# Edge passes of a graph network: a ring of gathered tiles and coefficients inside one-hot matrices over 32 targets

### Which function is being tuned?

```python
x = _layernorm(x + _L0_gnn_ref(...))   # two GCN convolutions
x = _layernorm(x + _L1_gnn_ref(...))   # relational convolution, 8 relations
x = _layernorm(x + _L2_gnn_ref(...))   # mean of neighbours, gate
x = _layernorm(x + _L3_gnn_ref(...))   # three attention layers: 8, 8 and 1 heads

# _rgcn, in L1
hw = jnp.einsum('nd,rdo->rno', x, weight)
msg = hw.reshape(N_REL * num_nodes, -1)[edge_type * num_nodes + src]
msg = msg * norm[:, None]          # norm = 1 / edges of this relation into this target
out = jax.ops.segment_sum(msg, dst, num_segments=num_nodes)
out = out + x @ self_weight + bias

# _gat_layer, in L3
h = (x @ W).reshape(n, heads, -1)
e = jax.nn.leaky_relu(al_src[src] + al_dst[dst], NEG_SLOPE)
ex = jnp.exp(e - emax[dst])
alpha = ex / (den[dst] + 1e-16)    # den: segment_sum of ex over the targets
out = jax.ops.segment_sum(h[src] * alpha[:, :, None], dst, num_segments=n)
```

### What does the change do?

Tiles of the three passes no longer come by fours with a common window. A pass now has 782 tiles, one gather each, into a ring of 16 slots; windows are 32 targets wide (100 of them), and a tile that spans windows is visited once for each, so that there are 896 visits with padding, handled in batches of 4. GpSimd's loop is written out for all tiles: it loads the visit that frees a slot into a register and waits for it, gathers, and waits for the landing of the gather five before.

VectorE builds one matrix of 128 edges x 256 columns for a visit: 8 heads x 32 targets with the coefficients in it, or 8 relations x 32 targets with ones. TensorE multiplies its halves by the unscaled rows into two PSUM banks. Each attention head has a column of ones that gives the denominator. Of the product of all heads with all features, ScalarE copies the 8 blocks of equal head to SBUF when a window ends, and clears the banks. The transposed one-hot matrix is made by VectorE from target numbers that a DMA spreads over the partitions, without TensorE. Each finished matrix raises its semaphore by itself.

The relational pass gathers rows of x (128 words); its sums for each relation and window go to HBM. A new phase "finish" loads them for 25 blocks of 128 nodes, divides by the counts (GpSimd), transposes, multiplies by the 8 relation weights and the self weight, and normalizes. The dense products "rel" and "self" and the normalization behind the pass are gone. The lists for all this are prepared at the start.

```diff
--- before.py
+++ after.py
-B = 4
-GROUP = B * P
-GROUPS = -(-E // GROUP)
-V = GROUPS + WINDOWS - 1
...
+DW = 32
+PER_BLOCK = P // DW
+PW = WINDOWS * PER_BLOCK
+BATCH = 4
+ROW_SLOTS = 16
+V = -(-(TILES + PW) // ROW_SLOTS) * ROW_SLOTS
+NB = V // BATCH
+T_CHUNKS = -(-TILES // P)
...
+LANDED = 5
+MCOLS = 8 * DW
...
-PHASES = [("conv", "gcn1"), ("conv", "gcn2"), ("dense", "rel"), ("dense", "self"), ("pass", "norm"), ("conv", "mean"),
+PHASES = [("conv", "gcn1"), ("conv", "gcn2"), ("pass", "rel"), ("finish", "rel"), ("conv", "mean"),
...
-DENSE = {"rel": (1, R * D, R * D), "self": (1, D, 0), "h1": (1, ROW, HC), "h2": (HC // P, ROW, HC), "h3": (HC // P, D + 2, 0)}
+DENSE = {"h1": (1, PRODUCT, HROW), "h2": (HC // P, PRODUCT, HROW), "h3": (HC // P, D + 2, 0)}
...
+        def windows_of(eng, b):
+
+            packed = eng.value_load(step_pack[0:1, b:b + 1] if isinstance(b, int) else step_pack[0:1, bass.ds(b, 1)],
+                                    min_val=2 ** TILE_SHIFT, max_val=(TILES + ROW_SLOTS + 1) * 2 ** TILE_SHIFT)
+            found = [packed & (2 ** PASS_BITS - 1)]
+            for k in range(BATCH - 1):
+                found.append(found[-1] + ((packed >> (PASS_BITS + k)) & 1))
+            return [nc.s_assert_within(eng.snap(w), 0, PW - 1, skip_runtime_bounds_check_because="the packed list holds windows only")
+                    for w in found] + [packed >> TILE_SHIFT]
+
+        def slot_of(eng, w, place):
+
+            return nc.s_assert_within(eng.snap((place + 2 ** PASS_BITS - w) & (ROW_SLOTS - 1)), 0, ROW_SLOTS - 1,
+                                      skip_runtime_bounds_check_because="four bits")
...
+            def store_rows(q):
+                sp.wait_ge(sem("conv_done"), chunk_of("gcn2", q) + 1)
+                ws = chunk_windows(q)
+                sp.dma_start(x_table[ws[0] * P:(ws[-1] + 1) * P, :].rearrange("(w p) c -> p w c", p=P), x_cur[:, ws[0]:ws[-1] + 1, :]
+                             ).then_inc(sem("x_rows_stored"), 16)
...
+                    def store_sums(w, s, turn):
+                        sp.wait_ge(sem("window_out"), out_at + w + 1)
+                        sp.dma_start(rel_sums[bass.ds(w, 1), :, :].rearrange("w p c -> p (w c)"), sums_out[:, s, :]).then_inc(sem(f"sums_stored{s}"), 16)
...
+                    def load_targets(i, u):
+                        if later(i, 1):
+                            sp.wait_ge(sem("onehot_turned"), turned + i * 4 + u - 3)
+                        sp.dma_start(targets_f[:, u, :], visit_rows.rearrange("(b v) e -> b (v e)", v=BATCH)[bass.ds(i * 4 + u, 1), :]
+                                     .rearrange("b e -> (b e)").partition_broadcast(P)).then_inc(sem(f"targets_loaded{u}"), 16)
...
+                if kind == "finish":
+                    for j in range(WINDOWS):
+                        pool.wait_ge(sem("scale_made"), j + 1)
+                        part = sums_in[:, j % 3, :, 0:D]
+                        pool.tensor_tensor(part, part, rel_scale[:, j % 2, :].unsqueeze(2).to_broadcast([P, 2 * PER_BLOCK, D]), ALU.mult
+                                           ).then_inc(sem("sums_scaled"), 1)
...
-                def gather(n, k):
-                    s = k % 2
-                    if later(n, 2):
-
-                        if what == "att8":
-                            pool.wait_ge(sem("half_weighted"), half + n - 1)
-                        else:
-                            pool.wait_ge(sem("sum_ready"), summed + n - 1)
-                    pool.wait_ge(sem("index_staged"), staged + n + 1)
-                    pool.sem_inc(sem("gather_turn"), 1)
-                    for b in range(B):
-                        if b == B // 2 and what == "att8" and later(n, 2):
-
-                            pool.wait_ge(sem("rows_used"), used + n - 1)
-                            pool.sem_inc(sem("gather_turn"), 1)
-                        pool.indirect_dma_start(rows_g[:, s, b, 0:cols], None, table,
-                                                bass.IndirectOffsetOnAxis(ap=index_now[:, k, b:b + 1], axis=0)
-                                                ).then_inc(sem(f"gathered{s * B + b}"), 16)
-
-                loop_visits(pool, lambda: None, gather, lambda: None, steps=LONG_TURN)
+                summed = before(phase, "sum_ready")
+                landed = {k: before(phase, f"gathered{k}") for k in range(ROW_SLOTS)}
+
+                for t in range(TILES + LANDED):
+                    if t < TILES:
+                        if t >= ROW_SLOTS:
+
+                            end = pool.value_load(tile_end[0:1, t - ROW_SLOTS:t - ROW_SLOTS + 1], min_val=1, max_val=V)
+                            pool.wait_ge(sem("sum_ready"), end + summed if summed else end)
+                            pool.sem_inc(sem("slot_freed"), 1)
+                        pool.indirect_dma_start(slots[:, t % ROW_SLOTS, :], None, table,
+                                                bass.IndirectOffsetOnAxis(ap=tile_src[:, t:t + 1], axis=0)
+                                                ).then_inc(sem(f"gathered{t % ROW_SLOTS}"), 16)
+                    if t >= LANDED:
+                        k = (t - LANDED) % ROW_SLOTS
+                        pool.wait_ge(sem(f"gathered{k}"), landed[k] + ((t - LANDED) // ROW_SLOTS + 1) * 16)
+                        pool.sem_inc(sem("rows_ready"), 1)
+                pool.sem_inc(sem("rows_ready"), ROW_SLOTS)
...
+                    def evict(j, q):
+                        s, w = q % 2, j * PER_BLOCK + q
+                        end = act.value_load(window_end[0:1, bass.ds(w, 1)], min_val=1, max_val=V)
+                        act.wait_ge(sem("sum_ready"), end + summed if summed else end)
+                        if what == "rel":
+                            if q >= 2 or later(j, 1):
+                                act.wait_ge(sem(f"sums_stored{s}"), (j * 2 + q // 2) * 16)
+                            for x in range(2):
+                                last = act.activation(sums_out[:, s, x * cols:(x + 1) * cols], banks[:, 2 * s + x, 0:cols], ACT.Copy)
+                        else:
+                            for h in range(HEADS):
+                                k = h % 4
+                                last = act.activation(wide[q * DW:(q + 1) * DW, bass.ds(j, 1), h * HEAD:(h + 1) * HEAD],
+                                                      banks[k * DW:(k + 1) * DW, 2 * s + h // 4:2 * s + h // 4 + 1, k * HEAD:(k + 1) * HEAD], ACT.Copy)
+                        last.then_inc(sem("window_out"), 1)
+                        act.wait_ge(sem("window_out"), out_at + w + 1)
+                        for x in range(2):
+                            last = act.activation(banks[:, 2 * s + x, 0:cols], x_cur[:, 0:4, :].rearrange("p w c -> p (w c)")[:, 0:cols], ACT.Copy, scale=0.0)
+                        last.then_inc(sem("sums_free"), 1)
+
...
+                    def look_up(i, u):
+                        b = i * 4 + u
+                        s = u % 2
+                        found = windows_of(pe, b)
+                        if u >= 2 or later(i, 1):
+
+                            pe.wait_ge(sem("joined"), at["joined"] + b - 1)
+                        pe.wait_ge(sem("onehot_turned"), at["onehot_turned"] + b + 1)
+                        for k in range(BATCH):
+                            block_of = nc.s_assert_within(pe.snap(found[k] >> (PER_BLOCK.bit_length() - 1)), 0, WINDOWS - 1,
+                                                          skip_runtime_bounds_check_because="a window's block")
+                            last = pe.matmul(banks[:, 4 + s, k * 6 * HEADS:(k + 1) * 6 * HEADS], onehot_t[:, s, k * P:(k + 1) * P],
+                                             values[:, bass.ds(block_of, 1), :], start=True, stop=True)
                         last.then_inc(sem("looked_up"), 1)
...
+                    def sum_rows(i, u):
+                        b = i * 4 + u
+                        found = windows_of(pe, b)
+                        slots = [slot_of(pe, found[k], u * BATCH + k) for k in range(BATCH)]
+                        pairs = [[nc.s_assert_within(pe.snap(((found[k] & 1) << 1) + x), 0, 3, skip_runtime_bounds_check_because="two bits")
+                                  for x in range(2)] for k in range(BATCH)]
+                        free = [pe.snap(found[k] + (at["sums_free"] + 1)) for k in range(BATCH)]
+                        if what == "rel":
+
+                            pe.wait_ge(sem("rows_ready"), found[BATCH] + at["rows_ready"] if at["rows_ready"] else found[BATCH])
+                            pe.sem_inc(sem("rows_seen"), 1)
+                        for k in range(BATCH):
+                            pe.wait_ge(sem("weights_made"), at["weights_made"] + b * BATCH + k + 1)
+                            pe.wait_ge(sem("sums_free"), free[k])
+                            pe.sem_inc(sem("sum_begun"), 1)
+                            for x in range(2):
```

(167 more changed lines are left out.)

646 lines of the change are left out of this document (302 added, 344 removed).

### Where does the old version spend its time?

How to read it: one execution, slowest core, us unless ns; L and a number is a source line. 1 busy time by engine, 2 the same in 40 slices (tenths; PEclk the granted TensorE clock), 3 DMA queues, 4 the chain that set the end, 5 groups by cost and what they waited for, 6 DMA issues and landing times.

```text
span 5704.7 us, 102124 instructions
## 1 busy us (share of the span) xinstructions
PE 4276.7 (75%) x22444; PEld 3294.4 (58%) x22445; DVE 3864.6 (68%) x12325; ACT 2202.1 (39%) x7087; POOL 2774.4 (49%) x2704
## 2 busy tenths in 40 slices
PE   6555559987777777596888888875788888885688
PEld 3321118845555555484666666664666666664687
DVE  8979991235555555446777777774577777777698
ACT  8703550031111111034454545442455545553554
POOL 0000000027777777302777777760577777774343
PEclk9979999975555555597999999997899999998899
DMA  1001237621121111344777777760577777774233
GB/s 57 1 9 66 102 137 293 265 112 52 52 52 52 52 52 52 132 180 133 201 202 201 202 199 201 200 188 33 162 203 202 202 200 202 201 201 121 87 131 106
DMA packets 253089, 784.21 MB, mean 137 GB/s; under 512 B 59353, under 2 KB 99205, under 8 KB 240207
## 3 DMA queue, kind: packets, MB, share of 16 engines
q0 software_dynamic: 168960, 533.63, 34.2%
q1 hardware_dynamic: 84047, 249.50, 11.8%
HBM read 712.56 MB, written 70.38 MB: 137 GB/s over the span
## 4 chain that ended last, share of the span: by engine, by line
POOL 32%; issue 31%; PE 16%; DVE 13%; ACT 4%; DMA 3%; DVEq 1%; POOLq 0%; ACTq 0%; SPq 0%
POOL arena L603 32%; PE banks L931 7%; PE banks L1115 2%; DVE arena L1322 2%; PE banks L908 2%; DVE arena L1150 1%; DVE arena L1535 1%; DVE arena L1319 1%; DVE arena L1538 1%; DVE x_cur L1367 1%; ACT arena L652 1%; ACT arena L657 1%; PE banks L1009 1%; PE banks L847 1%; PE banks L1102 1%
## 5 line engine op out<-in xcount | busy, mean ns | idle before, releaser
L603 POOL DMA_INDIRECT arena<-att_table,index_now x1760 | 1763.8, 1002 | 630.8 <-issue 598.9
L603 POOL DMA_INDIRECT arena<-rel_table,index_now x880 | 838.9, 953 | 1498.5 <-DVEq L1565 1230.6
L1074 PE MATMUL banks<-arena 128*128 128x260 f32 x3520 | 1113.6, 398 | 445.4 <-DVE arena L1619 445.4
L759 ACT ACTIVATE arena<-arena 128x64 f32<-128x64 f32 x3520 | 888.5, 335 | 1044.2 <-DVE arena L1614 1044.2
L1075 PE MATMUL banks<-arena 128*128 128x260 f32 x3520 | 1067.4, 385 | 0.0
L1074 PEld LDWEIGHTS banks<-arena 128*128 128x128 f32 x3520 | 638.8, 191 | 626.6 <-DVE arena L1619 407.4
L1619 DVE TENSOR_TENSOR arena<-arena 128x512 f32<-128x512 f32 x1320 | 836.2, 688 | 15.0
L780 ACT ACTIVATE onehot_t<-banks 128x512 bf16<-128x512 f32 x666 | 397.8, 597 | 1121.2 <-PE banks L1039 994.4
L1077 PE MATMUL banks<-arena 128*128 128x128 f32 x1760 | 644.2, 477 | 228.1 <-DMA arena<-rel_table,index_now 225.7
L1075 PEld LDWEIGHTS banks<-arena 128*128 128x128 f32 x3520 | 674.8, 192 | 105.6
L1077 PEld LDWEIGHTS banks<-arena 128*128 128x128 f32 x1760 | 446.6, 318 | 406.9 <-DMA arena<-rel_table,index_now 405.5
(11 more groups left out here) (262 smaller groups left out, 5397.3 us busy)
## 6 DMA issues: line engine op xcount, KB each, us to landing
arena<-c_matrix SPq DMA_DIRECT2D x36, 3200.0 KB, 10.6
arena<-c_matrix SPq DMA_DIRECT2D x28, 1600.0 KB, 6.9
c_matrix<-arena SPq DMA_DIRECT2D x200, 200.0 KB, 1.9
arena<-att_table,index_now POOLq DMA_INDIRECT x1760, 3.8
arena<-rel_table,index_now POOLq DMA_INDIRECT x880, 2.5
rel_table<-arena SPq DMA_DIRECT2D x26, 512.0 KB, 2.6
att_table<-arena SPq DMA_DIRECT2D x52, 256.0 KB, 2.0
arena<-target_rows SPq DMA_DIRECT2D x50, 64.0 KB, 2.9
```

What stands on the lines that cost most here:

```text
L603: pool.indirect_dma_start(rows_g[:, s, b, 0:cols], None, table, bass.IndirectOffsetOnAxis(ap=index_now[:, k, b:b + 1], axis=0)).then_inc(s ...
L759: last = act.activation(rows_w[:, s, b, h * HID:(h + 1) * HID], rows_g[:, s, b, h * HID:(h + 1) * HID], ACT.Copy, scale=rows_w[:, s, b, HC ...
L1074: pe.matmul(ps_sum[:, s, 0:HALF], hot, rows_w[:, s, b, 0:HALF], **flags)
```

### How fast was the old version?

| | |
|---|---|
| Time, median of 3 runs | 5712.02 us (5706.05 to 5714.56) |
| Profiled execution | 5706.5 us, span 5704.7 us |
| Mean granted TensorE clock | 0.864 of full speed |
| Busy share PE / DVE / ACT / POOL | 75% / 68% / 39% / 49% |
| Share of the chain of waits | POOL 32%, issue 31%, PE 16%, DVE 13% |
| GpSimd's gathers, busy | 838.9 us (x880, relations), 1763.8 us (x1760, attention) |

### Did it help?

Slower: a run takes 34.0% more time than it did.

The kernel takes 7650.4 us (7650.3 to 7650.98, 4 runs) against 5709.63 us before: ratio 1.3399, 95% interval 1.3375 to 1.3422. A third slower; the prediction was 5390 us.

A forecast was written before the change was run, and what follows sets the result against it. GpSimd's gathers were taken to bound the passes. From 5712 us, 322 came off for attention and 30 net for relations and finish, and 25 was added for preparation: about 5385; predicted 5390 us, 8 in 10 between 5240 and 5690.

The forecast's parts named there:

- GpSimd stays the limit, the other engines stay under it: Three edge passes: GpSimd remains the limit with 782 gathers for 880; TensorE, busy 966 us of an attention pass, stays under.
- 141 us of transposes: TensorE in an attention pass: 141 of its 966 us busy are transposes that go.
- The gather at 1.30 us: GpSimd in attention passes: each gather takes 1.30 us, 1017 us a pass, saving 161 us twice, 322.
- the finish: New phase, 25 blocks of 9 transposes and 10 products: 8 us each at low clock, 4 at high, about 160 us.
- 5 us of drain: Attention pass: 5 us of drain added to the 1017 us of gathers.
- The rival that was named: GpSimd: register load and extra wait double issue gap to 0.6 us, gather 1.55, kernel about 5970 us; slower had chance 0.14.
- The small terms: Outside the passes: the finish at about 160 us and the longer preparation of the lists at perhaps 25 us.
- The longer preparation: Start of the kernel: preparing the longer lists costs perhaps 25 us.

### Why was the prediction wrong?

The main cause of the loss: TensorE's instruction stream. In a pass each visit now finds its window, ring slot and PSUM banks in registers, and TensorE works through 71 instructions that are not matmuls for four visits, against 9 for four tiles before. In an attention pass they start 125 ns apart from its first microseconds to its end, 15876 of them in 1990 us: they are the pass. With TensorE's windows, slots and banks as constants, and all matmuls and waits kept, the kernel took 5665.57 us instead of 7650.4: 1985 us less, more than the whole loss of 1941. With 23520 more register instructions on TensorE (35 for a batch of four visits) it took 9896.88 us.

- **"GpSimd stays the limit, the other engines stay under it": the step that failed.** TensorE was sized by its busy time, 966 us of an attention pass before, less 141 us of transposes. Busy time counts matmuls and leaves out register and branch instructions; the forecast put these at nothing, and it was their number that the change multiplied. In the kernel after, one visit took 1.46 us and a batch 8.65 us (8.8 on average over the pass), so a pass of 224 batches about 1970 us, whatever the gathers did. The sign of it in the profile is idle time of TensorE released by "issue" (760.5 us before its sums and 304.4 before its look-ups, over the kernel), and GpSimd waiting for TensorE (977.6 us of an attention pass). The transposes that the forecast took off are this line of the kernel before:

```profile
L1039 PE MATMUL banks<-ident,arena 128*128 128x128 f32 x882 | 140.8, 282 | 0.0
```

- **Why busy time hid it.** The Trainium skill, page "Perfetto Trace Analysis", section "Sequencer Loop", says that a sequencer pushes engine instructions into the engine's queue but starts a control instruction itself, in its microcode. The trace agrees: the look-ups, which ran four in 0.26 us with constants, came 0.35 to 0.40 us apart with three register instructions between them, though nothing else was waited for.
- **The gather at 1.30 us: right in size.** With windows, slots and banks as constants on both TensorE and VectorE, 782 gathers took 980 us in the relational pass and 1034 and 1035 us in the attention passes, 1.25 and 1.32 us each, and the kernel 5365.85 us. That is 0.5% under the 5390 us forecast: the sum was that of a kernel whose TensorE and VectorE pay nothing for their registers. That it is so near is partly luck, since errors cancel: the finish (the new phase behind the relational pass) took some 50 us less than forecast, while the gathers of each attention pass took 17 us more than 782 at 1.30, and from the last of them to the next pass or to the end it took about 25 us longer than before (222 against 198, 513 against 488), where the sum had 5 us of drain. Such a kernel holds constants of one edge list, so it is a measure and no replacement.
- **The rival that was named (GpSimd's register load and second wait double its gap): wrong engine.** In the kernel with constants on TensorE and VectorE, GpSimd still loads a register and waits twice for each gather, and its gap was 0.30 to 0.36 us in six gathers in a row of an attention pass, against 0.30 before. Register work did cost the change its time, but on TensorE.
- **VectorE's share.** Constants on VectorE alone gave nothing (7657.84 us against 7650.4) while TensorE set the pace. Where TensorE had its constants already, they were worth 300 us (5665.57 to 5365.85): VectorE was the next limit, with 0.45 us of issue ahead of small products of 0.17 us.
- **Each matrix signalled by itself.** With one wait of TensorE for the four matrices of a batch the kernel took 7485.13 us, 165 us less. A wait for each matrix is one more instruction on the engine that was the limit; it explains a twelfth of the loss. What the finer signal is worth on a TensorE that isn't bound by instructions wasn't tried.
- **The clock: a consequence, not the cause.** The granted clock was 0.81 in the attention passes after (0.98 before) and 0.50 in the relational pass in both kernels; with constants on TensorE it was 0.98 and 0.81. Two stretches of an attention pass of the change (us, then PE, PEld, DVE, ACT, POOL, clock, DMA, GB/s) ran at 1.00, the higher level of 2.4 GHz, and at 0.65, most of it at the lower level of 1.2 GHz; one batch took 8.65 us in the first and 8.63 us in the second (its sums began at 4105.61, those of the next at 4114.24). At the lower clock TensorE was busy longer in a stretch (7.05 us against 5.68), but in time that the register instructions took anyway.

```profile
4000.00:4009.00 9.00, 5.68 (x22) 3.39 (x22) 3.25 (x12) 0.00 (x0) 3.81 (x4) 1.00 0.50 147
...
4105.63:4114.26 8.63, 7.05 (x21) 5.33 (x21) 3.19 (x11) 0.00 (x0) 3.96 (x4) 0.65 0.40 97
...
4105.61 6.78 PE L1162 MATMUL banks<-arena 128*128 x16 [1.56 <-ACT banks L850]
4112.23 0.46 PE L1141 MATMUL banks<-parts,arena 128*128 x4
4114.24 1.14 PE L1162 MATMUL banks<-arena 128*128 x4 [1.56 <-issue]
```

  In the relational pass the clock of the change was 0.50 all through. There 16 records took 5.25 us; with constants on TensorE, 17 records took 4.12 us, of which the first 3.58 us ran at 0.50 too.

```profile
1602.51 5.25 PE L1162 MATMUL banks<-arena 128*128 x16 [1.06 <-DVE arena L1732]
...
1332.15 4.12 PE L1174 MATMUL banks<-arena 128*128 128x129 f32 x17 [4.30 <-POOLq L699]
...
1332.15:1335.73 3.58, 3.58 (x17) 3.52 (x17) 0.00 (x0) 0.00 (x0) 2.73 (x3) 0.50 0.22 55
```

- **The small terms.** The finish was forecast at 160 us and took 102, with the 16 records of a block's products with the relation weights in 1.95 us, at a clock of 0.91: about what the forecast's own 4 us a block for the higher clock gives for 25 blocks. The longer preparation was forecast at 25 us; the first convolution's first load came at 873.84 us instead of 847.99, 26 us later.

### What carries over to other kernels?

Before an engine is said to have room, count the instructions of its loop that are not work: addresses from registers, decoding, waits. Here 71 of them for four visits, 125 ns apart, made a batch of 8.8 us, more than twice the 3.75 us of the products they served. Indirection that saves GpSimd a tenth of its gathers (880 to 782) must not be paid for by every matmul. It would follow to fix banks and slots by the loop's position and to let registers change once a turn; no run here tried that.

### What was not expected of the hardware?

- Register instructions of TensorE were not hidden behind its matmuls: 23520 more of them made the kernel 2246 us slower, 96 ns each; 1980 waits fewer made it 165 us faster, 83 ns each.
- VectorE hid them as long as it waited for another engine: 17451 fewer changed 7 us. Once it was the limit, a product of 0.17 us had 0.45 us of issue ahead of it, and four of them with constant addresses took 0.46 us together.
- Writing out the loops of TensorE and VectorE in three passes showed no cost: the kernel took 5365.85 us with 95831 instructions executed, fewer than the 102124 before.
- In an attention pass of the change the period of a batch did not follow TensorE's clock: 8.65 us at a granted clock of 1.00, 8.63 at 0.65.
